# Graph attention kernel: one instruction stream through both chunks of a group, a score slot of its own for GpSimd's blocks, exponentials over sets of two and three

**Trace summary.** The page is one execution under the profiler, slowest core; times in us unless marked ns, Lnnn a source line. Parts: engine busy times, 40 slices in busy tenths (PEclk is TensorE's granted clock), DMA queues, the critical chain, the costliest instruction groups (busy, mean ns, idle before and its releaser), DMA issues. The chain is left out here.

```text
span 11757.7 us, 378481 instructions
## 1 busy us (share of the span) xinstructions
PE 10782.3 (92%) x138570; PEld 5034.7 (43%) x138570; DVE 9939.5 (85%) x10282; ACT 10498.4 (89%) x9570; POOL 8129.2 (69%) x4114
## 2 busy tenths in 40 slices
PE   5749999999989999999899999999899999999877
PEld 4614444444444444444333333333333333333473
DVE  6349889888889988988799999999799999999738
ACT  3149999999989999999899999999899999999705
POOL 0007777777777877777688888888688888888600
PEclk7969999999999999999899999999899999999988
DMA  8694433333354334433433333333433333333354
GB/s 320 227 246 60 60 60 60 60 60 60 57 88 60 60 60 60 60 60 60 84 54 54 54 54 54 54 54 54 85 54 54 54 54 54 54 54 54 65 176 157
DMA packets 505805, 943.40 MB, mean 80 GB/s; under 512 B 100727, under 2 KB 453374, under 8 KB 454686
## 3 DMA queue, kind: packets, MB, share of 16 engines
q1 hardware_dynamic: 505724, 942.28, 41.8%
HBM read 799.88 MB, written 142.00 MB: 80 GB/s over the span
## 5 line engine op out<-in xcount | busy, mean ns | idle before, releaser
L1020 DVE SCALAR_TENSOR_TENSOR a_probs<-ps,a_adj 128x768 f32<-128x768 f32 (+1 forms) x9216 | 9003.0, 1020 | 1112.5 <-PE ps L913 955.3
L995 POOL TENSOR_TENSOR a_pool_probs<-a_pool_probs,a_adj 128x768 f32<-128x768 f32 (+1 forms) x4096 | 8112.7, 1981 | 2150.1 <-ACT a_pool_probs L970 2150.1
L975 ACT ACTIVATE a_probs<-a_probs 128x1536 f32<-128x1536 f32 (+3 forms) x5120 | 7376.6, 1466 | 87.8 <-DVE a_probs L1020 84.7
L913 PE MATMUL ps<-a_q,a_k 34*128 34x384 f32 (+1 forms) x26624 | 4466.7, 412 | 383.3 <-DVE a_probs L1020 188.9
L930 PE MATMUL ps<-a_probs,a_v 128*9 128x192 f32 (+1 forms) x73728 | 4222.4, 342 | 142.9 <-ACT a_probs L975 74.4
L970 ACT ACTIVATE a_pool_probs<-ps 128x768 f32<-128x768 f32 (+1 forms) x4096 | 3570.1, 872 | 32.0 <-PE ps L913 31.4
L913 PEld LDWEIGHTS ps<-a_q,a_k 34*128 34x128 f32 x26624 | 2186.0, 185 | 3011.0 <-ACT a_pool_probs L970 1090.9
L930 PEld LDWEIGHTS ps<-a_probs,a_v 128*9 128x9 f32 x73728 | 1636.7, 90 | 2083.4 <-ACT a_probs L975 1133.7
L930 PE MATMUL ps<-a_pool_probs,a_v 128*9 128x192 f32 (+1 forms) x32768 | 2220.5, 343 | 0.0
L930 PEld LDWEIGHTS ps<-a_pool_probs,a_v 128*9 128x9 f32 x32768 | 489.6, 88 | 928.9 <-issue 925.2
L126 ACT ACTIVATE g_rstd<-g_stat 128x26 f32<-128x26 f32 x2 | 0.5, 225 | 435.3 <-DVE g_stat L117 435.3
(11 more groups left out here) (181 smaller groups left out, 2058.9 us busy)
## 6 DMA issues: line engine op xcount, KB each, us to landing
a_k<-k_parts SPq DMA_DIRECT2D x2048, 208.0 KB
a_v<-v_ext SPq DMA_DIRECT2D x512, 117.0 KB
adj_t<-tr SPq DMA_DIRECT2D x26, 1664.0 KB, 6.4
g0tile<-adj_t SPq DMA_DIRECT2D x26, 1664.0 KB, 6.8
g2tile<-adj_t SPq DMA_DIRECT2D x26, 1664.0 KB, 6.9
nat<-in_adj SPq DMA_DIRECT2D x25, 1663.5 KB, 10.3
e_nat<-in_adj SPq DMA_DIRECT2D x25, 1663.5 KB, 6.9
a_q<-q_parts SPq DMA_DIRECT2D x2048, 12.0 KB
```

Of the source, the lines that this page charges most:

```text
L913: ins = nc.tensor.matmul(ps[:, slot + bank:slot + bank + half], kt[row:row + SCORE_ROWS, P * j:P * (j + 1)].bitcast(F32R), qt[row:row + SC ...
L975: nc.scalar.activation(both, both, ACT.Exp, scale=2.0).then_inc(sums_exped, 1)
L995: nc.gpsimd.tensor_tensor(flat(k), flat(k), adj_c[:, j, :], ALU.mult).then_inc(multiplied, 1)
L1020: v.scalar_tensor_tensor(out=halves(flat(k)), in0=score(j), scalar=SCALE / 2, in1=halves(adj_c[:, j, :]), op0=ALU.mult, op1=ALU.add).then_ ...
```

**Starting point.**

| what | value |
|---|---|
| median of 3 runs | 11760.45 us (11759.62 to 11761.13) |
| profiled execution, its time | 11759.47 us |
| profiled execution, its span | 11757.7 us |
| TensorE busy | 10782.3 us, 92% |
| VectorE busy | 9939.5 us, 85% |
| ScalarE busy | 10498.4 us, 89% |
| GpSimd busy | 8129.2 us, 69% |
| mean granted TensorE clock | 0.969 |
| DMA | 943.40 MB, mean 80 GB/s |

**Task.**

```python
N, D, H = 3327, 128, 8
q = (x @ Wq.T).reshape(d, n, h)        # d = 128 batches, n = 3327, h = 8
k = (x @ Wk.T).reshape(d, n, h)
v = (x @ Wv.T).reshape(d, n, h)
a = jnp.einsum('dnh,dmh->dnm', q, k) * scale
a = a + adj + adj
a = softmax(a, axis=2)
out = jnp.einsum('dnm,dmh->dnh', a, v).reshape(n, h * d)
x = layernorm(x + out @ Wo.T)
```

**Modification.** Of the 18 blocks that VectorE adds to, six sets of two and two sets of three are now exponentiated together (before: eight pairs and two single blocks). POOL_BLOCKS move so that one GpSimd block stands ahead of each set. Two of the three score slots now rotate among VectorE's blocks and the third serves GpSimd's blocks alone, each kind with a semaphore of its own. TensorE makes scores 4 blocks ahead for VectorE and 1 block ahead for GpSimd, and weighs a set 5 blocks after its last block and a GpSimd block 7 blocks after it, which may fall in the next batch. TensorE's loop runs over the batch pairs of both chunks of a group. The adjacency of the next chunk is loaded part by part, each part as soon as the last batch has used it; keys and queries are loaded once the batch is scored, apart from the values.

```diff
-SBUFS = 3
+DVE_SLOTS = 2
 ADJ_PARTS = ((0, 7), (7, 13), (13, 19), (19, BLOCKS))
 FINISH_AT = 9
-POOL_LAG = 4
 HIGH, BOUND, ADJ_BOUND = 30.0, 40.0, 5.0
 ROUND = 1.0001
-POOL_BLOCKS = (1, 4, 7, 10, 13, 17, 20, 23)
+POOL_BLOCKS = (0, 3, 6, 9, 13, 16, 19, 22)
+SETS = ((1, 2), (4, 5), (7, 8), (10, 11, 12), (14, 15), (17, 18), (20, 21), (23, 24, 25))
+RING = 4
...
     if n_pool:
-        alone = [(j,) for j in range(BLOCKS) if not any(abs(j - p) <= 1 for p in pool_blocks)]
-        sets = sorted([(p - 1, p + 1) for p in pool_blocks] + alone)
+        sets, ring, pool_slots = SETS, RING, 4
+        dve_ahead, pool_ahead, set_lag, pool_lag = 4, 1, 5, 7
     else:
-        sets = [(j, j + 1) for j in range(0, BLOCKS, 2)]
+        sets, ring, pool_slots = [(j, j + 1) for j in range(0, BLOCKS, 2)], 2, 0
+        dve_ahead, pool_ahead, set_lag, pool_lag = 2, 0, 0, 0
     n_sets = len(sets)
     part_of = [n for n, (begin, end) in enumerate(ADJ_PARTS) for _ in range(begin, end)]
     set_of = {j: n for n, js in enumerate(sets) for j in js}
-    ahead_by, ring, pool_slots = (4, 4, 4) if n_pool else (2, 2, 0)
+    set_size = [max(len(js) for js in sets[n::ring]) for n in range(ring)]
     def weighed_at(k):
         b, j = divmod(k, BLOCKS)
-        return b * BLOCKS + (min(j + POOL_LAG, BLOCKS - 1) if by_pool[j] else sets[set_of[j]][-1])
-    weigh_at = [[k for k in range(units) if weighed_at(k) == at] for at in range(units)]
-    first_weighed, *_, last_weighed = (k for ks in weigh_at[:BLOCKS] for k in ks)
+        return k + pool_lag if by_pool[j] else b * BLOCKS + sets[set_of[j]][-1] + set_lag
+    def scored_at(k):
+        return k - (pool_ahead if by_pool[k % BLOCKS] else dve_ahead)
+    score_at = [[k for k in range(2 * units) if scored_at(k) == at] for at in range(units)]
+    scored_first = sorted((k for k in range(BLOCKS) if scored_at(k) < 0), key=lambda k: (scored_at(k), k))
+    weigh_at = [[k for k in range(-units, units) if weighed_at(k) == at] for at in range(2 * units)]
+    in_order = [k for ks in weigh_at for k in ks if 0 <= k < BLOCKS]
+    first_weighed, last_weighed = in_order[0], in_order[-1]
+    first_scored = min(range(BLOCKS), key=lambda j: (scored_at(j), j))
...
-        dve_ring = mem.sb(name + "probs", [P, ring, 2, nb, P])
+        dve_ring = [mem.sb(f"{name}probs{n}", [P, set_size[n], nb, P]) for n in range(ring)]
...
+        def score_place(j):
+            return 2 * BANK * (DVE_SLOTS if by_pool[j] else dve_rank[j] % DVE_SLOTS)
         def score(j):
-            at = 2 * BANK * (j % SBUFS)
-            return ps[:, at:at + 2 * BANK].rearrange("p (b c) -> p b c", b=2)[:, :, 0:half]
+            return ps[:, score_place(j):score_place(j) + 2 * BANK].rearrange("p (b c) -> p b c", b=2)[:, :, 0:half]
...
+            def all_scored(batches):
+                sp.wait_ge(scores_ready[False], batches * n_dve)
+                if n_pool:
+                    sp.wait_ge(scores_ready[True], batches * n_pool)
...
-            with sp.Fori(0, chunks) as c:
+            at = first * P
+            load_adj(0, 0)
+            load(0, 0, at)
+            load_v(BATCHES - 1, 0)
+            for part in range(1, len(ADJ_PARTS)):
+                load_adj(0, part)
+            load(1, 1, at)
+            load_v(BATCHES - 2, 1)
+            for c in range(chunks):
                 at = (first + c * nb) * P
                 done = c * BATCHES
-                stores = done * per_store
-                for value in (at, done, stores, done * n_dve, done * n_pool):
-                    sp.compute_val(value)
-                sp.wait_ge(added, done * n_dve)
-                sp.wait_ge(multiplied, done * n_pool)
-                load_adj(c, 0)
-                sp.wait_ge(batch_summed, done)
-                sp.wait_ge(stored, stores)
-                load(0, BATCHES - 1, 0, at)
-                for part in range(1, len(ADJ_PARTS)):
-                    load_adj(c, part)
-                load(1, BATCHES - 2, 1, at)
                 with sp.Fori(0, turns - 1) as t:
                     for b in range(2):
                         d = 2 * t + b
-                        stores, used, ready = (done + d) * per_store, done + d + 1, done + c + d + 2
+                        stores, used, ready = (done + d) * per_store, done + d + 1, done + d + 2
                         v_at = (BATCHES - 3 - b) - 2 * t
-                        for value in (stores, used, ready, v_at):
+                        for value in (stores, used, ready, used * n_dve, used * n_pool, v_at):
                             sp.compute_val(value)
                         sp.wait_ge(stored, stores)
+                        all_scored(used)
+                        load(d + 2, b, at)
                         sp.wait_ge(batch_summed, used)
-                        load(d + 2, v_at, b, at)
+                        load_v(v_at, b)
                         store(ready, d, b, at)
-                for b in range(2):
-                    d = BATCHES - 2 + b
-                    stores, ready = (done + d) * per_store, done + c + d + 2
-                    for value in (stores, ready):
-                        sp.compute_val(value)
-                    sp.wait_ge(stored, stores)
-                    store(ready, d, b, at)
+                done = (c + 1) * BATCHES
+                more = c + 1 < chunks
+                then = at + width
+                if more:
+                    all_scored(done - 1)
+                    load(0, 0, then)
+                    sp.wait_ge(batch_summed, done - 1)
+                    load_v(BATCHES - 1, 0)
+                    for part, (begin, end) in enumerate(ADJ_PARTS):
+                        sp.wait_ge(added, (done - 1) * n_dve + dve_rank[end - 1] + (not by_pool[end - 1]))
+                        if n_pool:
+                            sp.wait_ge(multiplied, (done - 1) * n_pool + pool_rank[end - 1] + by_pool[end - 1])
+                        load_adj(c + 1, part)
+                sp.wait_ge(stored, (done - 2) * per_store)
+                store(done, BATCHES - 2, 0, at)
+                if more:
+                    all_scored(done)
+                    load(1, 1, then)
+                    sp.wait_ge(batch_summed, done)
+                    load_v(BATCHES - 2, 1)
+                sp.wait_ge(stored, (done - 1) * per_store)
+                store(done + 1, BATCHES - 1, 1, at)
...
-            def scores(k, batch):
-                b, j = k // BLOCKS, k % BLOCKS
-                before, of = (j - SBUFS, b) if j >= SBUFS else (BLOCKS - 1 - (BLOCKS - 1 - j) % SBUFS, b - 1)
-                if of >= 0:
-                    if by_pool[before]:
-                        pe.wait_ge(scores_exped, (batch + of) * n_pool + (pool_rank[before] + 1))
-                    else:
-                        pe.wait_ge(added, (batch + of) * n_dve + (dve_rank[before] + 1))
-                slot, kt, qt = 2 * BANK * (j % SBUFS), k_tile[b % 2], q_tile[b % 2]
+            def scores(k, batch, pair, begun):
+                of, j = divmod(k, BLOCKS)
+                b = of % 2
+                if j == first_scored:
+                    pe.wait_ge(loaded[b], (pair + of // 2 + 1) * per_load)
+                if by_pool[j]:
+                    if begun or of or pool_rank[j]:
+                        pe.wait_ge(scores_exped, (batch + of) * n_pool + pool_rank[j])
+                elif begun or of or dve_rank[j] >= DVE_SLOTS:
+                    pe.wait_ge(added, (batch + of) * n_dve + (dve_rank[j] + 1 - DVE_SLOTS))
+                place = score_place(j)
...
-            def weigh(k, batch, c):
-                b, j = divmod(k, BLOCKS)
+                ins.then_inc(scores_ready[by_pool[j]], 1)
+            def weigh(k, batch, pair):
+                of, j = divmod(k, BLOCKS)
+                b = of % 2
                 if by_pool[j]:
-                    pe.wait_ge(multiplied, (batch + b) * n_pool + (pool_rank[j] + 1))
+                    pe.wait_ge(multiplied, (batch + of) * n_pool + (pool_rank[j] + 1))
                 else:
-                    pe.wait_ge(sums_exped, (batch + b) * n_sets + (set_of[j] + 1))
+                    pe.wait_ge(sums_exped, (batch + of) * n_sets + (set_of[j] + 1))
                 if j == first_weighed:
-                    pe.wait_ge(acc_read, batch + c + b)
-                p = flat(k)[0:rows_of[j], :]
+                    pe.wait_ge(v_loaded[b], (pair + of // 2 + 1) * LOAD)
+                    pe.wait_ge(acc_read, batch + of)
+                p = flat(k % units)[0:rows_of[j], :]
...
-            def turn(batch, pair, c, final):
+            def turn(pair, begun, final):
+                batch = pair * 2
                 for k in range(units):
-                    ahead = k + ahead_by
-                    if ahead < units or not final:
-                        if ahead == BLOCKS:
-                            pe.wait_ge(loaded[1], (pair + 1) * per_load)
-                        if ahead == units:
```

(77 more changed lines are left out.)

**Outcome.** Change in run time: -2.3%.

The changed kernel took 11494.72 us, median of 4 runs (11487.19 to 11497.9), beside 11760.79 us for the kernel before: ratio 0.9769, 95% interval 0.9752 to 0.9786, so 266 us less. The forecast was 11578 us, with a range from 11500 us. The profiled execution of the changed kernel has a span of 11496.1 us.

A forecast was written before the change was run, and what follows sets the result against it. The prediction took ScalarE as the limit of the steady attention and summed 92 us for fewer activations, 60 us for idle time and 30 us for chunk boundaries to 182 us less, so 11578 us, range 11500 to 11690 us.

The forecast's parts named there:

- ScalarE is the limit in the steady part: Steady attention: ScalarE sets the pace, busy 399.78 of 400 us in 7-wide and 393.62 in 6-wide chunks.
- Two activations fewer a batch save about 0.09 us each: Each attention batch: 16 ScalarE activations instead of 18 with the same elements, 92 us less over 512 batches.
- ScalarE's idle time in the 6-wide chunks: 6-wide chunks: most of ScalarE's 6.4 us idle in 400 should go, up to 75 us, counted as 60.
- scores for VectorE no longer wait behind a GpSimd block's exponential: 6-wide chunks: the reason given, with later weighing of sets, for ScalarE's idle time mostly going, counted as 60 us.
- Each boundary saves 15 us: Two chunk boundaries: adjacency load starts about 13 us earlier, plus some drain; 30 us in all, the stall not vanishing.
- No new limit on TensorE: Steady attention: TensorE, busy 386 to 388 of 400 us, switches less between weighing sets and GpSimd blocks; no new limit.
- The way in which the time was to end on the other side: VectorE, with two slots, waits 0.3 us more at each of 8 sets: some 300 us added, 12060 us; slower 0.07.

**Why the prediction was right in direction and too small in size.**

The main cause of the 266 us. ScalarE sets the pace of the attention. In the kernel before it lost 0.44 us in each 6-wide batch and 0.18 us in each 7-wide one, right after the batch end: TensorE weighed the last two blocks of a batch before it made the scores that VectorE and then ScalarE needed next. The changed kernel has no such gap, and that is worth about 131 us net. Weighing past the batch end is shown to be the greater part of it (0.27 of the 0.44 us, 0.15 of the 0.18 us); what took the rest away wasn't separated. Two activations fewer a batch gave about 92 us, the two chunk boundaries inside the groups about 48 us, and at the boundary between the groups ScalarE lost 47.6 instead of 51.7 us. That makes 275 us. In the traces the stretch from the start of VectorE's first add to that of its last fell from 10249.3 to 9973.4 us, by 276 us. What follows it took 17 us longer in the changed kernel's profile (681.2 against 664.1 us), but 678.6 us too in the variant of the kernel before that weighs past every second batch end and leaves this part as it was, so it isn't put down to the change.

1. "ScalarE is the limit in the steady part, busy 399.78 of 400 us in a 7-wide and 393.62 in a 6-wide chunk": right. After the change it is busy 400.00 of 400 us in both widths, with less work in each batch.

2. "Two activations fewer a batch save about 0.09 us each, 92 us": right. With the two sets of three split into a pair and a single block each, and everything else of the change kept, the kernel took 11600.4 us, 103 us more by the ratios, and each batch 0.18 us more in the trace, 0.09 us an activation. The price was got by taking the overlap of neighbours, 0.12 us, off the 0.22 us that the listed durations say; that leaves 0.10 rather than the 0.09 us that was used, so 102 us, which the runs can't tell from 92. The Trainium skill, "Perfetto Trace Analysis", section "Optimizing Scalar/DVE Operations", gives about 93 ns of engine time for each ScalarE operation on SBUF and says that the profiled latency is about twice this, because the write-acknowledgement half overlaps with the next instruction; the trace agrees with 0.09 us an activation.

3. "ScalarE's idle time in the 6-wide chunks, 6.4 us in 400, mostly goes, 60 us": this is the step that failed, and it was a term of the sum that was mis-sized. The stalls were worth 131 us. The term was read from the idle column, and this begins to count only when the listed duration of the activation before is over, some 0.15 us after the next could have started (an activation listed with 0.84 us, where the next usually starts after 0.69). So a stall of 0.44 us was listed as 0.29 us in the 6-wide chunks, and one of 0.18 us in the 7-wide chunks as nothing: 0.2 us idle in 400, "99.9% busy". The distances between starts in the same trace showed both: 1.13 us where 0.69 is usual, and 0.97 where 0.79 is. So 71 of the 84 us by which the forecast fell short (182 against 266 us) are this term's, and most of the others the chunk boundaries' (step 5).

4. "Because scores for VectorE no longer wait behind a GpSimd block's exponential and sets are weighed later": half right. Weighing past the batch end, put alone into every second batch of the kernel before, made it 49 us faster (ratio 0.9958, 0.9944 to 0.9973), and at those batch ends took 0.27 of the 0.44 us and 0.15 of the 0.18 us away, with the shared slots kept. So the batch end was the greater part. The slots can't be judged alone. With the changed kernel's order of blocks and three shared slots, all scored four ahead, the kernel took 15656 us, and with GpSimd's blocks scored one ahead 12709 us, against 11495 us with a slot of their own. So the new order of blocks needs the own slot; that the slot is a gain by itself isn't shown.

5. "Each boundary saves 15 us, since the 10 MB of adjacency still have to be loaded": right in mechanism, mis-sized. ScalarE's loss at the two boundaries fell from 35 and 40 us to 14 and 13 us, 48 us in all instead of 30. With the load put back behind the whole last batch the losses were 24 and 28 us, so the earlier start gives 25 us, near the 30 us forecast (the time of that run, 11523.45 us, is 14 us up by the ratios, with overlapping intervals, and doesn't decide it). The unbroken stream and the other early loads give 23 us, for which the forecast had counted next to nothing.

6. "No new limit on TensorE": right. Its busy time fell from 386 to 375 of 400 us in the 7-wide chunks although more batches were done.

7. The way in which the time was to end on the other side, VectorE waiting 0.3 us more at each set: it didn't happen. VectorE's waits for scores in 400 us of a 7-wide chunk fell from 30.1 to 22.3 us. VectorE's scores can still come to set the pace, in another way than the one feared: with weighing kept inside its batch and everything else of the change kept, the kernel took 13836 us, and VectorE stood 1.99 us at a batch end behind seven weighings in a row.

**What to carry to other kernels.**

On the engine that sets the pace, measure from start to start over one whole period and compare each distance with the usual one for its form; the idle column leaves out what the listed duration of the instruction before covers, and a short stall in each period can be worth more than the work taken out. An in-order engine that finishes one period before it feeds the next can stall everybody behind it, so let its finishing work run into the next period. Order of blocks, slots, lags and distances ahead belong together: with the weighing kept in its batch, or the slots shared, and the rest of the change left standing, the kernel was 8 to 33% slower than the one before the change, so the values of the parts don't add up to that of the whole.

**What the runs showed of the hardware.**

The listed duration of an activation grows as long as ScalarE runs without a gap. Activations of 128x896 from PSUM are listed with 926 ns on average before and 1272 ns after, while the distance to the next start is mostly 0.79 to 0.80 us in both. In the kernel before they are listed with 0.90 us right after the long gap of a batch, rise by about 0.01 us from one to the next to 0.95 us, and fall back to 0.90 at the next gap. In the kernel after, where no gap comes, they start at 0.90 us behind the boundary of the groups (5535 us), stand at 1.12 us at 5599 us and between 1.25 and 1.28 us at 5900 us; at the next chunk boundary they are back at 0.90. With the sets of three split, where no gap comes either, they stand at 1.43 to 1.45 us at 6600 us. Why isn't shown. So a duration that falls back marks a stall, also one that the idle column doesn't list. The distances are steadier: 0.69, 1.38 and 2.03 us for 768, 1536 and 2304 elements, 0.79, 1.59 and 2.35 us for 896, 1792 and 2688, the first of each three read from PSUM, the others from SBUF. The Trainium skill, "ScalarE: Activation LUTs", section "What ACT_TABLE_LOAD costs", gives a duration of 186 ns + 0.833 ns for each element where scale and bias are immediate, and an overlap of about 93 ns between neighbours; an estimate from that page is 932 ns for 896 elements. The 926 ns of the kernel before agree with it and the 1272 ns of the kernel after don't. The distances between starts grow by (2.35 - 1.59) / 896 = 0.85 ns an element, near the 0.833.

In the variants in which TensorE pauses in each batch, its granted clock is lower. The mean over the span is 0.97 in the kernels before and after, and 0.83 (weighing inside the batch), 0.86 (shared slots, four ahead) and 0.90 (shared slots, one ahead) in these, that is, 1.2 GHz instead of 2.4 GHz for part of the time. In the last of them TensorE pauses for 1.34 us up to 2007.33 us, and the clock then goes from 1.00 to 0.50 and is back at 1.00 in 2012 to 2014 us:

```profile
2007.30:2008.00 0.70, 0.67 (x10) 0.42 (x14) 0.19 (x1) 0.70 (x1) 0.65 (x1) 1.00 0.99 190
2009.00:2010.00 1.00, 1.00 (x12) 0.62 (x6) 0.00 (x0) 0.29 (x1) 0.20 (x1) 0.50 0.30 29
```

Six score matmuls of the same form, in the slow stretch and after it:

```profile
2009.38 1.33 PE L952 MATMUL ps<-a_q,a_k 34*128 34x384 f32 x6
...
2012.14 0.80 PE L952 MATMUL ps<-a_q,a_k 34*128 34x384 f32 x6
```

So part of what those kernels lost goes with the lower clock. How much was not separated.
